# An adaLN transformer block: ScalarE begins with the table set that holds both exponential and logarithm

## The edit

One instruction is put ahead of everything in ScalarE's stream. It loads, by name, the set of tables that holds both the exponential and the logarithm. The activations themselves stay as they are.

```diff
         @block.scalar
         def _(act):
+            act.preload_act_table_set("natural_log_exp_and_others")
             act.wait_ge(c_t, 1)
             act.activation(c_e[:, :], ps_pv[:, 0:B * KT], ACT.Exp, scale=-1.0).then_inc(c_ex, 1)
```

## The program it belongs to

```python
h = _layernorm(x) * (1 + ca) + sa
x = x + ga * attn(h)     # q, k, v = h@wq, h@wk, h@wv; rope; softmax(q k^T * HD**-0.5, causal) @ v; @ wo
h = _layernorm(x) * (1 + cb) + sb
x = x + gb * ffn(h)      # h@W_base.T + b_base, plus softmax gate, threshold, 8 experts (A_w, B_w)
```

## Where the time went without the edit

| what | value |
|---|---|
| median of 3 runs | 1,989.39 us (1,989.1 to 1,995.7) |
| the profiled execution: time, span | 1,989.97 us, 1,988.2 us |
| busy TensorE, ScalarE, VectorE, GpSimd | 1,708.6 (86%), 1,154.9 (58%), 1,005.4 (51%), 611.9 us (31%) |
| mean granted clock of TensorE | 0.915 |
| TensorE / ScalarE busy, granted clock, 500 to 750 us | 218.29 / 203.56 us of 250, 0.94 |
| the same, 1,000 to 1,250 us | 220.39 / 198.96 us of 250, 0.95 |
| the same, 1,250 to 1,500 us | 203.53 / 193.14 us of 250, 0.82 |
| the same, 1,600 to 1,700 us | 100.00 / 10.35 us of 100, 1.00 |

### Profiler output for the unedited kernel

One profiled execution on the slowest core, in us unless ns is written; L12 is line 12 of the kernel. 1 busy time (PEld: TensorE's weight loads), 2 busy tenths in 40 slices (PEclk: granted clock), 3 DMA queues, 4 the chain that ended last, 5 costly groups with the idle time before them and its releaser, 6 DMA issues. The chain is left out here.

```text
span 1988.2 us, 29839 instructions
## 1 busy us (share of the span) xinstructions
PE 1708.6 (86%) x9459; PEld 1222.5 (61%) x9459; DVE 1005.4 (51%) x3248; ACT 1154.9 (58%) x2496; POOL 611.9 (31%) x483
## 2 busy tenths in 40 slices
PE   3676898889888897988988889898858999999997
PEld 0244665666565564665666666565536788888885
DVE  1544554555565464545646556556533455444443
ACT  1325778888887887768778778787774111110110
POOL 1432423324242230422313224133031243333432
PEclk8787999998998997999999999999758999999998
DMA  9732223343432227122232232321253211111111
GB/s 320 254 101 69 48 71 91 85 127 91 107 105 70 70 67 244 46 65 68 65 77 65 49 83 57 73 61 42 74 128 103 104 43 55 64 64 64 42 53 43
DMA packets 170787, 174.53 MB, mean 88 GB/s; under 512 B 20898, under 2 KB 120562, under 8 KB 170644
## 3 DMA queue, kind: packets, MB, share of 16 engines
q1 hardware_dynamic: 166484, 164.42, 29.7%
q10 hardware_dynamic: 4160, 8.39, 1.2%
HBM read 96.68 MB, written 25.21 MB: 61 GB/s over the span
## 5 line engine op out<-in xcount | busy, mean ns | idle before, releaser
L1471 ACT ACTIVATE probsT<-ps_s 128x512 f32<-128x512 f32 (+2 forms) x640 | 326.7, 552 | 246.8 <-PE ps_s L1229 231.6
L1656 DVE CUSTOM_DVE_ANT_0 rows_sb<-ps_t,mask 128x512 f32<-128x512 f32 (+3 forms) x512 | 296.8, 587 | 212.5 <-PE ps_t L1197 193.2
L1435 ACT ACTIVATE rows_sb<-rows_sb,bias_m 128x640 f32<-128x640 f32 (+7 forms) x512 | 394.6, 774 | 10.0 <-DVE bias_m L1674 9.9
L1197 PE MATMUL ps_t<-stk 96*128 96x512 f32 (+3 forms) x768 | 287.0, 379 | 81.4 <-ACT v_all L1423 40.6
L1229 PE MATMUL ps_s<-stk 98*128 98x512 f32 (+3 forms) x768 | 260.5, 412 | 61.2 <-ACT probsT L1471 51.7
L1197 PEld LDWEIGHTS ps_t<-stk 96*128 96x128 f32 x768 | 157.8, 206 | 149.8 <-ACT v_all L1423 54.6
L1229 PEld LDWEIGHTS ps_s<-stk 98*128 98x128 f32 x768 | 144.0, 209 | 171.0 <-ACT probsT L1471 76.6
L1697 DVE TENSOR_TENSOR ps_s<-ps_s,mask_t 128x128 f32<-128x128 f32 (+1 forms) x384 | 123.0, 341 | 206.1 <-PE ps_s L1229 204.7
L1254 PE MATMUL ps_pv<-probsT,v_all 128*32 128x256 f32 (+1 forms) x2816 | 197.1, 376 | 1.0 <-ACT probsT L1471 1.0
L1656 DVE CUSTOM_DVE_ANT_0 rows_sb<-ps_t,mask,smax_part 128x128 f32<-128x128 f32 (+3 forms) x256 | 140.9, 550 | 82.1 <-PE ps_t L1197 56.3
L1821 POOL TENSOR_TENSOR rope_b<-rope_b,rope_sin 128x512 f32<-128x512 f32 x64 | 82.3, 1286 | 302.8 <-DVE rope_b L1641 302.8
(11 more groups left out here) (193 smaller groups left out, 3254.2 us busy)
## 6 DMA issues: line engine op xcount, KB each, us to landing
stk<-rot SPq DMA_DIRECT2D x384, 128.0 KB, 2.4
probsT<-in_L_wmod_dram SPq DMA_DIRECT2D x5, 2048.0 KB, 9.9
wm_one<-in_L_wmod_dram SPq DMA_DIRECT2D x5, 2048.0 KB, 8.9
w_raw<-in_L_attn_wq_dram SPq DMA_DIRECT2D x16, 512.0 KB, 4.1
w_raw<-in_L_attn_wk_dram SPq DMA_DIRECT2D x16, 512.0 KB, 4.5
w_raw<-in_L_attn_wv_dram SPq DMA_DIRECT2D x16, 512.0 KB, 4.1
attn_scratch<-attn_sb SPq DMA_DIRECT2D x128, 64.0 KB, 3.1
a_raw<-attn_scratch SPq DMA_DIRECT2D x16, 512.0 KB, 5.0
```

The source lines that it names most:

```text
L1197: pe.matmul(bank[:, 0:c1 - c0], stk[0:3 * HD, u % 2, 0, qt // 4, h, qt % 4 * P:(qt % 4 + 1) * P], stk[0:3 * HD, u % 2, 1, part, h, 0:c1 - ...
L1435: act.activation(row, row, ACT.Exp, bias=bias_m[:, qt, h:h + 1], scale=SCALE, accum_out=sums[:, qt // 4, h, qt % 4:qt % 4 + 1]).then_inc(s ...
L1471: act.activation(probsT[:, w % 4, hs[0]:hs[-1] + 1, 0:n], s_bank[(NS * u + k) % 3][:, 0:len(hs) * n].rearrange("p (h n) -> p h n", h=len(hs)),
L1656: dve.tensor_tensor_reduce(rows_sb[:, to, at + c0:at + c1], bank[:, 0:n], mask[:, BANK - n:BANK] if last else mask[:, 0:1].broadcast_to([P ...
```

## On the chip

New time over old: 0.9228, so faster.

The changed kernel takes 1,836.78 us (median of 4 runs, 1,831.45 to 1,841.83) against 1,989.24 us before: the ratio is 0.9228, 95% interval 0.9195 to 0.9262, or 152 us less.

What follows compares the result with a forecast made beforehand. The prediction took TensorE, then ScalarE, as busiest in the attention, holding each other up through small PSUM rings. Waits (96 us) plus clock (26 us) gave 122 us, from 1,989 to 1,867 us; 8 in 10 between 1,825 and 1,920 us.

Steps and rivals of the forecast that it cites:

- All loads but the first go: ScalarE's loads around the 64 logarithms: with one set holding both functions, 129 loads (164 us) fall to one at the start.
- The way to no gain by loads that the compiler keeps: ScalarE's stream: the compiler still puts a load before each function; time stays at 1,989 us; within 0.5% given 0.06.
- The loads lie ahead of TensorE's waits: Attention: TensorE's waits follow right behind ScalarE's loads; about 120.5 us in reach, 80% of them, some 96 us, going.
- The late logarithm matters of its own: Attention: VectorE too stands still for the logarithm, partly passed on in TensorE's 28.9 us of waits; no separate gain given.
- The clock: TensorE in the attention: fewer pauses return about a third of the granted clock's shortfall, 6% of 1,300 us: 26 us.
- The rival, that the loads turn into idle time of ScalarE: Attention: if TensorE's order and VectorE's maxima set the waits, 164 us become ScalarE idle time; within 0.5% given 0.06.

## Review

### Why the prediction was right, and where it was short

**The cause.** Before the change ScalarE loaded a table set of 1.283 us ahead of each of the 64 logarithms and another behind it, and it works in order. The time of these loads at these two places is the whole gain of 152 us: with 128 loads of the set that was already there put back at the same places, the changed kernel took 1,990.96 us, within 0.3% of the kernel before (ratio 1.0007, 0.9988 to 1.0026).

**All loads but the first go.** Right: 129 became 1, and ScalarE's busy time fell by 160.7 us. The way to no gain by loads that the compiler keeps did not come about. The prediction's 164 us are 128 loads, not 129; the first one stays.

**The loads lie ahead of TensorE's waits.** Right in direction and nearly in size. The prediction took three waits of TensorE, 120.5 us (for a bank of the transposed scores, for the copy of V that frees a row bank, and for VectorE at the turn of the maxima), and counted 80%, 96 us, as going. They fell by 80.1 us, to 40.4 us, and TensorE's idle time by 81.4 us. What was counted too high is the wait for the copy of V, which kept 29.6 of 40.6 us; the waits for a score bank and at the turn kept 5.0 of 51.0 and 5.8 of 28.9 us. The chain behind the logarithm passed some on: the wait for the rest of the maxima rose from 16.0 to 23.8 us.

**The late logarithm matters of its own.** The prediction said so in passing, without a number. With the loads ahead of the logarithms alone the kernel took 1,915.69 us, with the loads behind them alone 1,883.85 us: 79 and 47 us over the changed kernel. The first kind delays the same queue by the same time, and also VectorE, which waits for the logarithm, and TensorE's turn of the maxima (27.2 us of waits, against 5.8 us).

**The clock.** This is the step that failed, in its size: 26 us were expected back, a third of a shortfall taken as 6% of 1,300 us. The time that TensorE was busy at the lower of its two clock levels fell from 263.3 to 153.7 us, and half of that, 55 us, is what the faster clock can have given back: twice the term. Two things were too low. The 6% left out the last part of the attention (0.82 from 1,250 to 1,500 us); over 250 to 1,500 us the clock was 0.91, a shortfall of 112 us and not 78. And about half of it came back and not a third: over the same work after the change the clock was 0.95, a shortfall of 56 us. Another 12 us of TensorE's busy time went that the prediction had no term for; they fit the ends of matmuls that no longer stand alone ahead of a pause (an estimate of 0.17 us at each of 69 waits fewer). So busy time fell by 66.8 us in all for the same 9,459 matmuls, at a mean clock of 0.944 against 0.915. The misses have opposite signs: 15 us too many in the waits, 29 us too few in the clock and the 12 us turn the predicted 122 us into the 148 us between the profiled executions (152 us by the medians).

That pauses pull the clock down was tried on the kernel before. There, pauses of 1.13 and 1.85 us behind a pair of loads were followed by 6.6 us at a granted clock of 0.55, in which a 512-column matmul started every 0.43 us and not every 0.23 us. With all the loads kept and idle matmuls in two waits of 12 units, the kernel went from 1,990.5 to 1,971.09 us (ratio 0.9906, 0.9879 to 0.9933), and the clock behind these waits was 1.00 in eleven units and 0.90 in one. It gave 19 and not the 34 us expected, since that estimate took the fall to 0.55 for all 12 units: in the kernel before, the clock had stayed at 1.00 behind three of them and been 0.74 behind four, a shortfall of 22 us in all. Pauses of 1.38, 0.42 and 2.37 us were followed by a clock of 1.00, and pauses of 1.38, 0.42 and 2.38 us, 85 us later, by one of 0.53; what decides between the two was not measured.

With only one kind of load the costs do not add up to those of both, 126 us against 154 us. In the profiled executions the difference is 38.8 us, of which 25.5 us are busy time of TensorE (74.5 less 27.7 and 21.3) and 13.3 us idle time. How the 66.8 us of the change divide among the single pauses was not measured.

**The rival, that the loads turn into idle time of ScalarE.** It was wrong for the loads where they stood: ScalarE had 160.7 us less to do, and its idle time grew only from 833.3 to 845.8 us. It holds for most of them elsewhere: with 128 loads, four in each unit, ahead of waits in which ScalarE stood idle anyway, ScalarE was as busy as before the change (1,153.3 us) and the kernel took 1,867.87 us. Another choice of gaps, without the one ahead of the second logarithm, took 1,870.19 us: the wait at the turn of the maxima was gone (26.1 to 6.3 us), and the wait for the copy of V had grown to 45.1 us in its place. So 121 to 123 us of the 154 hang on the places of the loads. The other 31 to 33 us remained in both arrangements tried; whether they are the price of ScalarE's work itself or of these two choices of places is open.

### What to carry to other kernels

Count the table loads in the profile; where two functions alternate, look for a set that holds both, and price the loads by what waits right behind them in the engine's queue and not by their sum (the same 128 loads cost 154 us at one choice of places and 31 us at another). A function whose result starts a chain over other engines, as the logarithm does here, costs more when it is late than its neighbour in the queue. And where many small pauses of TensorE go, price the clock as well, by the time that TensorE is busy at the lower level over the whole stretch and not behind one pause: here it gave back some 55 us beside the 81.4 us of the pauses themselves.

### What was not expected of the hardware

- A load of the set that is already loaded takes the full time: 1,283 ns, as for a change of sets.
- Two pauses of 1.13 and 1.85 us within 7.4 us, in which TensorE was still busy for 4.48 us, were followed by 6.6 us at a granted clock of 0.55; 264 idle matmuls in such pauses of 12 units kept it at 1.00 behind all but one and made the kernel 19 us faster.
- Pauses alike to within 0.01 us (1.38, 0.42 and 2.37 or 2.38 us) were followed by a granted clock of 1.00 at 524 us and of 0.53 at 608 us.
- The cost of two delays is not the sum of the costs of each: 79 and 47 us alone, 154 us together.
